# Decode and mean products in two column groups, and stacking copies in two halves

**Trace summary.** One profiled execution on the slowest core, in us unless ns is written; L12 is line 12 of the kernel. 1 busy time (PEld: TensorE's weight loads), 2 busy tenths in 40 slices (PEclk: granted clock), 3 DMA queues, 4 the chain that ended last, 5 costly groups with the idle time before them and its releaser, 6 DMA issues. The chain is left out here.

```text
span 4484.5 us, 105873 instructions
## 1 busy us (share of the span) xinstructions
PE 3494.7 (78%) x42622; PEld 1953.1 (44%) x42622; DVE 2432.5 (54%) x3696; ACT 1709.4 (38%) x3362; POOL 546.2 (12%) x475
## 2 busy tenths in 40 slices
PE   0379999999999999999993655599899987455554
PEld 0234444444444444444441345466666653222322
DVE  6255656666656666656644743377777765221121
ACT  0234444444443444444433300045445544333332
POOL 0001111111111111111111100022222210000000
PEclk9689999999999999999996756699999999555555
DMA  6554454444444444444504200000000000000000
GB/s 118 101 125 102 101 123 102 112 116 102 114 109 102 114 113 102 118 105 104 123 20 106 52 4 5 9 10 9 9 9 14 9 10 0 1 19 0 19 19 19
DMA packets 95127, 285.57 MB, mean 64 GB/s; under 512 B 34603, under 2 KB 42931, under 8 KB 74259
## 3 DMA queue, kind: packets, MB, share of 16 engines
q1 hardware_dynamic: 91347, 269.04, 25.4%
q0 software_dynamic: 3392, 10.89, 1.0%
HBM read 49.02 MB, written 25.37 MB: 17 GB/s over the span
## 5 line engine op out<-in xcount | busy, mean ns | idle before, releaser
L475 PE MATMUL ps<-conv_hi,cw_glu_hi 128*128 128x512 f16 x2048 | 782.7, 382 | 22.7 <-issue 21.4
L477 PE MATMUL ps<-conv_hi,cw_glu_lo 128*128 128x512 f16 x2048 | 780.8, 381 | 8.7 <-issue 8.7
L476 PE MATMUL ps<-conv_lo,cw_glu_hi 128*128 128x512 f16 x2048 | 780.6, 381 | 0.0
L1906 PE MATMUL ps<-rn_yx,fw_vw 128*32 128x32 f32 x4096 | 331.4, 252 | 315.7 <-ACT rn_yx L1917 313.5
L468 PE MATMUL ps<-conv_zz,cw_toep 64*32 64x64 f32 x16384 | 299.4, 221 | 137.6 <-DMA conv_zz<-conv_zw 106.2
L1906 PEld LDWEIGHTS ps<-rn_yx,fw_vw 128*32 128x32 f32 x4096 | 193.5, 141 | 453.7 <-ACT rn_yx L1917 451.3
L706 DVE STREAM_TRANSPOSE conv_y<-conv_zw 128x512 f32<-128x512 f32 x256 | 159.4, 680 | 422.4 <-ACT conv_zw L566 421.9
L468 PEld LDWEIGHTS ps<-conv_zz,cw_toep 64*32 64x32 f32 x16384 | 256.6, 109 | 270.2 <-issue 270.2
L1917 ACT ACTIVATE rn_yx<-ps 64x32 f32<-64x32 f32 x1024 | 194.6, 190 | 427.2 <-PE ps L1906 427.0
L566 ACT ACTIVATE conv_zw<-ps 128x512 f32<-128x512 f32 x256 | 151.2, 597 | 517.8 <-PE ps L468 517.8
L476 PEld LDWEIGHTS ps<-conv_lo,cw_glu_hi 128*128 128x128 f16 x2048 | 201.3, 98 | 285.6 <-issue 90.6
(11 more groups left out here) (336 smaller groups left out, 5651.9 us busy)
## 6 DMA issues: line engine op xcount, KB each, us to landing
conv_zz<-conv_zw SPq DMA_DIRECT2D x256, 264.0 KB, 5.1
conv_zz<-conv_zw SPq DMA_DIRECT2D x256, 263.9 KB, 5.3
conv_z<-conv_zs SPq DMA_DIRECT2D x64, 1024.0 KB, 6.6
conv_xio<-in_x_dram SPq DMA_DIRECT2D x64, 256.0 KB, 5.1
prep_xall<-in_x_dram SPq DMA_DIRECT2D x8, 1024.0 KB, 28.1
conv_tokens<-conv_xio POOLq DMA_DIRECT2D x32, 256.0 KB, 2.9
aw_x<-conv_tokens SPq DMA_DIRECT2D x8, 1024.0 KB, 22.6
attn_residual<-tn_res SPq DMA_DIRECT2D x32, 256.0 KB, 3.1
```

Of the source, the lines that this page charges most:

```text
L475: pe.matmul(o, w.glu_hi[:, k, col], cell(t.hi, par, k, j), start=(k == 0), stop=False)
L476: pe.matmul(o, w.glu_hi[:, k, col], cell(t.lo, par, k, j), start=False, stop=False)
L477: return pe.matmul(o, w.glu_lo[:, k, col], cell(t.hi, par, k, j), start=False, stop=(k == CH - 1))
L1906: mm = pe.matmul(ps[k:k + Q, n % 8, 0:B], f.vw[:, k:k + Q], t.yx[:, n, :], start=True, stop=True)
```

**Starting point.**

- time, median of 3 runs: 4515.04 us (4513.81 to 4515.71)
- profiled execution, its own time: 4486.09 us
- its span: 4484.5 us
- TensorE (PE) busy: 3494.7 us, 78%
- VectorE (DVE) busy: 2432.5 us, 54%
- ScalarE (ACT) busy: 1709.4 us, 38%
- GpSimd (POOL) busy: 546.2 us, 12%
- granted TensorE clock, mean: 0.857 of full speed

**Task.**

```python
u = x.reshape(Bsz, S, L)                              # after a group norm of x
h = jnp.einsum('bdl,de->ble', u, W_enc) + b_enc       # encode: 64 -> 512
y = irfft(rfft(z, n=n_fft) * rfft(K, n=n_fft), n=n_fft)[..., :L]   # z = h transposed, K has 32 taps
y = y + D[:, None] * z
y = jax.nn.gelu(jnp.swapaxes(y, 1, 2))
g = y @ W_glu + b_glu                                 # 512 -> 1024
g = g[..., :512] * jax.nn.sigmoid(g[..., 512:])
h = _layernorm(h + g, ln_gamma, ln_beta)
out = h @ W_dec + b_dec                               # decode: 512 -> 64
x = x + out
```

**Patch.** Decode: the weights keep only their 64 columns, and each product is cut into two, tokens 0 to 255 to output partitions 0 to 63 and tokens 256 to 511 to partitions 64 to 127 (two column groups of TensorE). The 64 columns of 1/512 go; instead GpSimd adds the four `sv` tiles as it adds the squares (six additions a block in place of three), and four products of 64 columns by 256 tokens give both means. The square of the mean becomes a ScalarE step of its own after these products. `dec`, `rs` and the output tile have 128 partitions of half the length, and loads and stores of the output tile become two DMAs of half the size each. The eight stacking copies become sixteen, first columns 0 to 1055 of `zw` (the first 16 of each 32 channels), then 1056 to 2111, each half with a semaphore of its own; Toeplitz products 0 and 1 wait for the first, 2 and 3 and the first GELU for the second.

```diff
+    HK = BK // 2
...
-            xio=([P, GB, L], F32), u=([P, GT], F16), zs=([P, 2, NT, BK], F32), z=([P, NT, NT, BK], F32), zw=([P, COLS], F32), zz=([P, 2, COLS], F32),
+            xin=([C, GB, L], F32), xo=([P, GB, L // 2], F32), u=([P, GT], F16), zs=([P, 2, NT, BK], F32), z=([P, NT, NT, BK], F32), zw=([P, COLS], F32), zz=([P, 2, COLS], F32),
             y=([P, NT, BK], F32), hi=([P, NT, NT, BK], F16), lo=([P, NT, NT, BK], F16),
-            th=([P, 2, BK], F32), sv=([P, 2, BK], F32), sq=([P, 2, BK], F32), qs=([P, BK], F32), dec=([P, NT, BK], F32),
-            rs=([P, NT, BK], F32)))
-        xin, xo = t.xio[0:C, :, :], t.xio[C:P, :, :]
-        dec, rs = t.dec[C:P, :, :], t.rs[C:P, :, :]
+            th=([P, 2, BK], F32), sv=([P, 2, BK], F32), sq=([P, 2, BK], F32), qs=([P, 2, BK], F32), dec=([P, NT, HK], F32),
+            rs=([P, NT, HK], F32)))
+        xin, xo, dec, rs = t.xin[:, :, :], t.xo[:, :, :], t.dec[:, :, :], t.rs[:, :, :]
         zw = t.zw[:, :].rearrange("p (i e k) -> p i e k", i=Q, e=GB)
         zo = t.zw[:, 0:NBLK * Q].rearrange("p (k i) -> p k i", i=Q)
         zz = t.zz[:, :, :].rearrange("p s (i e k) -> p s i e k", i=Q, e=GB)
         XT = KK + 1
-        s = sems(nc, ctx, "conv", "xin0 xin1 xo0 xo1 zc0 zc1 st0 st1 u nl z_ps z_sb xt tp_ps gelu yt hi lo glu th gl sv sq pool "
-                                  "stack dec vps dout var ln rstd ml fin passed sp_passed")
+        s = sems(nc, ctx, "conv", "xin0 xin1 xo0 xo1 zc0 zc1 st0 st1 u nl z_ps z_sb xt tp_ps gelu yt hi lo glu th gl sv sq pool sqm "
+                                  "stk0 stk1 dec vps dout var ln rstd ml fin passed sp_passed")
+        stacked = (s.stk0, s.stk1)
...
-                            reached(sp, stored[e], g * 16)
+                            reached(sp, stored[e], g * 32)
                             sp.sem_inc(s.sp_passed, 1)
                             src = i.x[g * GB + e] if isinstance(g, int) else i.x[bass.ds(g * GB + e, 1)].squeeze(0)
-                            sp.dma_start(xo[:, e, :], src.rearrange("c h w -> c (h w)")).then_inc(xo_in[e], 16)
+                            src = halves(src.rearrange("c h w -> c (h w)"))
+                            for u in range(2):
+                                sp.dma_start(xo[C * u:C * u + C, e, :].rearrange("p (n i) -> p n i", i=HK), src[:, :, u, :]).then_inc(xo_in[e], 16)
                     if high:
                         c, to = (j - 1) % 4, par if j == 0 else 1 - par
+                        sp.wait_ge(stacked[1], (b + 5 if nxt else b + 4) * 16 * 8)
+                        sp.sem_inc(s.sp_passed, 1)
...
-                    for r in range(2):
-                        for q in range(2):
-                            src = t.zw[Q * (2 * r + q):Q * (2 * r + q) + Q, :]
-                            sp.dma_start(t.zz[C * r:C * r + Q, q, :], src).then_inc(s.stack, 16)
-                            sp.dma_start(t.zz[C * r + Q:C * r + C, q, 1:COLS], src[:, 0:COLS - 1]).then_inc(s.stack, 16)
+                    for u in range(2):
+                        lo, hi = COLS // 2 * u, COLS // 2 * (u + 1)
+                        first = max(lo, 1)
+                        for r in range(2):
+                            for q in range(2):
+                                src = t.zw[Q * (2 * r + q):Q * (2 * r + q) + Q, :]
+                                sp.dma_start(t.zz[C * r:C * r + Q, q, lo:hi], src[:, lo:hi]).then_inc(stacked[u], 16)
+                                sp.dma_start(t.zz[C * r + Q:C * r + C, q, first:hi], src[:, first - 1:hi - 1]).then_inc(stacked[u], 16)
...
-                    if kk == 0:
-                        hold(pe, s.passed, s.stack, (job + 1) * 16 * 8)
+                    if kk % 2 == 0:
+                        hold(pe, s.passed, stacked[kk // 2], (job + 1) * 16 * 8)
...
-                    pe.matmul(D[0], w.wc[:, m, :], t.sv[:, m % 2, :], start=(m == 0), stop=(m == CH - 1)).then_inc(s.dec, 1)
+                    for u in range(2):
+                        mm = pe.matmul(D[0][C * u:C * u + C, 0:HK], w.wc[:, m, :], t.sv[:, m % 2, HK * u:HK * u + HK], start=(m == 0), stop=(m == CH - 1))
+                    mm.then_inc(s.dec, 1)
 
                 def squares(b):
-                    pe.wait_ge(s.pool, (b + 1) * 3)
+                    pe.wait_ge(s.pool, (b + 1) * 6)
                     reached(pe, s.var, b)
-                    pe.matmul(D[1], w.mean512[:, :], t.qs[:, :], start=True, stop=True).then_inc(s.vps, 1)
+                    for k in range(2):
+                        for u in range(2):
+                            mm = pe.matmul(D[1][C * u:C * u + C, HK * k:HK * k + HK], w.mean512[:, :], t.qs[:, k, HK * u:HK * u + HK], start=True, stop=True)
+                    mm.then_inc(s.vps, 1)
...
+                        act.wait_ge(stacked[1], (job + 1) * 16 * 8)
...
-                    reached(act, s.pool, b * 3 + (-1, 0, 1, 1)[m])
+                    reached(act, s.pool, b * 6 + (-2, 0, 2, 2)[m])
                     act.activation(t.sq[:, m % 2, :], t.sv[:, m % 2, :], ACT.Square).then_inc(s.sq, 1)
 
                 def decoded(g, b, j):
                     act.wait_ge(s.dec, (b + 1) * CH)
                     if j == 0:
                         reached(act, s.fin, g * GB)
-                    act.activation(dec[:, j, :], D[0][0:C, :], ACT.Copy)
-                    act.activation(rs[:, j, :], D[0][C:P, :], ACT.Square).then_inc(s.dout, 1)
+                    act.activation(dec[:, j, :], D[0][:, 0:HK], ACT.Copy).then_inc(s.dout, 1)
+
+                def mean_square(b, j):
+                    act.wait_ge(s.vps, b + 1)
+                    act.activation(rs[:, j, :], D[1][:, 0:HK], ACT.Square).then_inc(s.sqm, 1)
 
                 def deviation(g):
 
                     act.preload_act_table_set("natural_log_exp_and_others")
                     act.wait_ge(s.var, (g + 1) * NT)
-                    act.activation(rs, rs, ACT.Ln, bias=w.lneps[C:P, :]).then_inc(s.ln, 1)
+                    act.activation(rs, rs, ACT.Ln, bias=w.lneps[:, :]).then_inc(s.ln, 1)
...
+                    if prev:
+                        mean_square(b - 1, (j - 1) % 4)
...
+                        pool.wait_ge(s.sv, b * CH)
+                        pool.wait_ge(s.pool, (b - 1) * 6 + 4)
+                        pool.tensor_tensor(t.qs[:, 0, :], t.qs[:, 0, :], t.sv[:, 1, :], ALU.add).then_inc(s.pool, 1)
                         pool.wait_ge(s.sq, b * CH)
-                        pool.wait_ge(s.pool, (b - 1) * 3 + 2)
-                        pool.tensor_tensor(t.qs[:, :], t.qs[:, :], t.sq[:, 1, :], ALU.add).then_inc(s.pool, 1)
+                        pool.tensor_tensor(t.qs[:, 1, :], t.qs[:, 1, :], t.sq[:, 1, :], ALU.add).then_inc(s.pool, 1)
                     if glu:
+                        pool.wait_ge(s.sv, b * CH + 2)
+                        reached(pool, s.vps, b)
+                        pool.tensor_tensor(t.qs[:, 0, :], t.sv[:, 0, :], t.sv[:, 1, :], ALU.add).then_inc(s.pool, 1)
                         pool.wait_ge(s.sq, b * CH + 2)
-                        reached(pool, s.vps, b)
-                        pool.tensor_tensor(t.qs[:, :], t.sq[:, 0, :], t.sq[:, 1, :], ALU.add).then_inc(s.pool, 1)
+                        pool.tensor_tensor(t.qs[:, 1, :], t.sq[:, 0, :], t.sq[:, 1, :], ALU.add).then_inc(s.pool, 1)
+                        pool.wait_ge(s.sv, b * CH + 3)
+                        pool.wait_ge(s.pool, b * 6 + 2)
+                        pool.tensor_tensor(t.qs[:, 0, :], t.qs[:, 0, :], t.sv[:, 0, :], ALU.add).then_inc(s.pool, 1)
                         pool.wait_ge(s.sq, b * CH + 3)
-                        pool.wait_ge(s.pool, b * 3 + 1)
-                        pool.tensor_tensor(t.qs[:, :], t.qs[:, :], t.sq[:, 0, :], ALU.add).then_inc(s.pool, 1)
+                        pool.tensor_tensor(t.qs[:, 1, :], t.qs[:, 1, :], t.sq[:, 0, :], ALU.add).then_inc(s.pool, 1)
                     if prev and j == 0:
                         for e in range(GB):
                             pool.wait_ge(s.fin, (g - 1) * GB + e + 1)
                             dst = t_d[(g - 1) * GB + e] if isinstance(g, int) else t_d[bass.ds((g - 1) * GB + e, 1)].squeeze(0)
-                            pool.dma_start(dst, xo[:, e, :]).then_inc(stored[e], 16)
+                            for u in range(2):
+                                pool.dma_start(halves(dst)[:, :, u, :], xo[C * u:C * u + C, e, :].rearrange("p (n i) -> p n i", i=HK)).then_inc(stored[e], 16)
...
+                    reached(dve, s.pool, (b - 1) * 6 + (3, 5, 7, 7)[m])
...
-                    dve.wait_ge(s.dout, b + 1)
-                    dve.wait_ge(s.vps, b + 1)
-                    dve.tensor_tensor(rs[:, j, :], D[1][C:P, :], rs[:, j, :], ALU.subtract).then_inc(s.var, 1)
+                    dve.wait_ge(s.sqm, b + 1)
+                    dve.tensor_tensor(rs[:, j, :], D[1][:, HK:BK], rs[:, j, :], ALU.subtract).then_inc(s.var, 1)
...
```

(31 more changed lines are left out.)

**After the run.** Change in run time: -3.8%.

| | before | after |
|---|---|---|
| time, median | 4514.43 us (4507.33 to 4515.71, 4 runs) | 4341.24 us (4331.46 to 4342.62, 4 runs) |
| ratio, 95% interval | | 0.9615 (0.9598 to 0.9632) |
| convolution, first to last instruction | 2238 us | 2072 us |
| one block of 512 tokens (mean of 40) | 33.41 us | 30.89 us |

The kernel became 173 us faster, 167 us of it in the convolution. The prediction was 4400 us with a range of 4368 to 4445 us: the direction was right, and the gain was half as large again as forecast.

The account below looks back on a forecast made before the run. The prediction took TensorE to bound the convolution and summed 1.6 (decode) + 0.35 (copies) - 0.15 (extra loads and waits) = 1.8 us a block, times 64 = 115 us: 4515 - 115 = 4400 us, 8 in 10 between 4368 and 4445.

Parts of the forecast that it names:

- TensorE as the bound: In the convolution TensorE is busy 380.56 of 400 us, every other engine far less, so it bounds the kernel there.
- 0.40 us off each decode, 1.6 us a block: Four decode products a block, 0.86 us each: cut into two overlapping column groups, each saves 0.40 us, 1.6 us a block.
- the rate of 64 records in a row, 16 ns each: Toeplitz products, four column groups wide: 64 records of 0.21 us pass in 1.03 us, taken as showing that column groups overlap.
- The means do not gain: four small products in two rounds cost what one large one did: Means products on TensorE: four small ones in two rounds cost the same as one large one, so no gain.
- extra weight loads and waits: On TensorE, added weight loads and waits give back about 0.15 us a block of the gain.
- TensorE waits 0.52 us a block for the stacking copies; I take 0.35: Ahead of the first Toeplitz product, which now needs only half the copies: 0.35 us of the 0.52 us wait saved.
- GpSimd and VectorE: GpSimd's six additions a block, about 1.4 us each, still fit; they slow VectorE somewhat, which has idle time (250.35 of 400 busy).
- The feared half microsecond a block: Slower case, chance 0.05: GpSimd additions stretch VectorE and hold back TensorE's tiles, column groups hardly overlap; about 4545 us.

**Why the prediction was wrong.**

**What the change was worth.** The convolution runs 64 blocks. A block went from 33.41 to 30.89 us, 2.52 us less, and the largest part of that, 1.22 us, is stalls: about 1.0 us in which TensorE had stood still because its own program had not arrived, and about 0.2 us in which it then ran at a granted clock of 0.5. The prediction had no term for it. The rest is 0.68 us of TensorE work saved and 0.62 us of waiting for the stacking copies. Times 64: 78 + 44 + 40 = 162 us of the 173 measured; the rest lies outside the steady blocks and was not traced. The prediction summed 1.8 us a block to 115 us. Its own terms, put right, give 0.68 + 0.62 = 1.3 us, or 83 us, so that it came as near to 173 as it did by luck: its decode term was too large while the largest term was missing.

**TensorE as the bound: right.** It was busy 95% of the steady stretch (380.56 of 400 us) and is now busy 99.7% (398.85 us).

**"0.40 us off each decode, 1.6 us a block": the size was wrong.** The halves do overlap: 256 tokens in two column groups take 0.59 us where 512 in one took 0.86. But the f16 product ahead of each now holds the engine 0.31 us instead of 0.22, so that three of the four decodes gain 0.18 us each; the fourth stands between two Toeplitz groups, which are narrow too, so that the wide product had paid for the change of shape there, and gains 0.47 us (1.06 to 0.58). Together that is 1.0 us, not 1.6. The Trainium skill, page "TensorEngine Tiling (Array Packing)", section "Key Properties", says that changing the tiling mode drains TensorE; the trace agrees, with 0.1 us more ahead of every change from the 128 x 128 shape to a narrower one. The prediction took the rate of 64 records in a row, 16 ns each, and a decode is four records between two switches.

**"The means do not gain: four small products in two rounds cost what one large one did": wrong.** They cost 0.25 us more a block (1.02 + 0.31 for 0.86 + 0.22), by the same switch and eight short records for two long ones. The 0.15 us that the prediction took off for extra weight loads and waits shows as 0.04 us: the f16 product behind a narrow group holds 0.23 us instead of 0.22, four times a block. By records that is 1.0 - 0.25 - 0.04 = 0.7 us for decode and means together, and 0.68 by the split, where 1.6 - 0.15 was forecast. Every kernel with the old decode has 31.4 us of work a block (six kernels, 31.37 to 31.43) and every one with the new decode 30.7 (five kernels, 30.73 to 30.75), whatever else was changed; so this term is settled at 43 us, or 46 by the blocks that have neither wait nor stall (31.40 and 30.68 us).

**"TensorE waits 0.52 us a block for the stacking copies; I take 0.35": too small.** All of it went, 0.62 us by the split above. The first half of the copies now lands 4 to 6 us ahead of the products that need it, where the last copy used to land 0.4 us ahead of them in every block.

**The step that failed most was one that was not there.** The prediction took all idle time of TensorE that could come back to be the wait for the stacking copies, 18.8 us in the 1200 us of the wait list. The same list has these lines, and the prediction put them at nothing without a reason:

```profile
PE ps L468 <- issue: 19.5, 22, 3.2
PE ps L475 <- issue: 15.5, 5, 3.4
PE ps L477 <- issue: 5.1, 4, 1.4
```

They are 40.1 us in 36 blocks, 1.1 us a block, and no cost of issuing. The stalls were up to 3.6 us long, recurred with the loop of eight blocks, and each ended 1.2 to 1.6 us after the end of a 16 KB load of instructions. The Trainium skill, page "Runtime: NRT & Kernel Launch", section "Instruction fetch mechanics", says that an engine's program is streamed in blocks of 16 KiB by a DMA queue of its own while the engine runs, and calls the cost of crossing such a block mostly hidden; the trace agrees on the size and the queue, and differs on the cost, which was 1.1 us in a block of 33.41, and 1.36 us with the half clock behind the stalls. In the kernel before, the first load behind the start of a block's Toeplitz products came as the 1 MB copy of `z` was nearly through: in each of eleven blocks it began 0.5 to 1.1 us before that copy landed. That alone makes no stall, as seven of eleven blocks of the kernel with only the decode part changed have it too (0.3 to 0.9 us before) and its stalls are 0.18 us a block; where in the program the loaded pieces end counts as well, as the moves below show. The Toeplitz products are the dense part of the program, 64 records in 1.03 us where an f16 product takes 0.22 us, and the stalls lay in them or at most 1.7 us behind them.

**Shown, and by what.** That the place of the program decides the stalls is shown by moving it. With 128 semaphore increments ahead of TensorE's loop, and nothing else, the old kernel ran in 0.9876 of its time and had no stall; with 64 it had none behind an instruction load either, but a longer wait for the copies, 1.59 us instead of 0.62, and the old time. The same 128 increments made the kernel with only the decode part of the change slower, from 0.9753 to 0.9915 of the time before. That the copies matter as well is shown by a pair with the same products and holds on TensorE: with the copies in halves on two semaphores the stalls were 0.03 us a block, with whole copies 1.50. That the two halves of the change removed the same stalls is shown by their sum: the copies alone saved 138 us, decode alone 114 us, both 173. On top of the copies the decode part is worth 38 us of convolution (2110 to 2072 us), close to its 43 us of work.

**What the copies did to the stalls.** In the kernel after it is not the hold of the `z` copy (0.9627 of the time before without it, 0.9615 with it, the intervals overlap), and the smaller size of the copies is only part (sixteen halves with one wait for all: stalls 0.98 us a block, ratio 0.9893). The rest came with what goes beside the halves: the two semaphores, a second hold on TensorE, the held `z` copy and ScalarE's wait. With the copies changed alone, an instruction load began 1.3 to 2.7 us ahead of the first Toeplitz products in ten of eleven blocks, in the kernel before in none of eleven. But in the kernel after it did so in two of twelve only, and its stalls are 0.14 us all the same, so such an early load is not shown to be the reason. Which of these parts removes the stalls, and whether the kernel after would have stalls too if its program lay elsewhere, was not tried and stays open.

**GpSimd and VectorE: right.** Six additions a block in place of three fit: from 600 to 1800 us TensorE never waited for one. VectorE's `lo` step, which has two inputs, went from 948 to 1221 ns on average, and it did so wherever GpSimd had the six additions (1221 ns with only the decode part changed, 953 ns with only the copies changed); VectorE's busy time went from 250.35 to 275.52 us of 400; TensorE did not wait for it. The feared half microsecond a block did not come.

**What to carry to other kernels.**

Idle time of a busy TensorE that the profile puts down to "issue", in pieces of microseconds and at fixed places of a loop, is to be held against the instruction loads before anything is predicted from it, since a change that touches the program's length or the queued copies can remove or bring it. When two parts of a change are timed alone, their sum against the whole tells whether they removed the same thing, and a kernel with the program merely moved tells how much of a gain is the place: here 1.2% to 1.6% of the time. A narrower tile between wide products has to be priced with the switch on either side, from a row that has the switch in it, and not from a long run of narrow ones.

**What the runs showed of the hardware that was not expected.**

- Instruction loads of 16 KB took 0.9 to 2.0 us each, about 3.2 a block, and were rarely closer than 3.4 us from start to start. In and just behind the Toeplitz products that was too slow at a few places of the loop, and TensorE went on 1.2 to 1.6 us after a load had ended.
- Six of eleven such stalls of 2.8 us and more were followed by 3.4 us at a granted clock of 0.5, in which f16 products started every 0.42 us instead of 0.22.
- 128 increments of a semaphore ahead of a loop made one kernel of 4500 us 1.2% faster and another one 1.6% slower; 64 changed the first by nothing measurable.
- Splitting eight DMAs of 264 KB into sixteen of 132 KB cost nothing in the copies' total time: from first issue to last landing they took 11.9 to 12.9 us where the eight took 12.4 to 13.2, and the wait for all of them fell from 0.62 to 0.29 us a block.
